# Causal attention: the remainder of the row maxima, while they are split into three parts, is kept in PSUM instead of SBUF

## The chip, the cores and the metric

The kernel runs on one core of a Trainium2 chip. The metric is the device time of one execution in microseconds. The engines are TensorE (PE in the profile; PEld are its weight loads), VectorE (DVE), ScalarE (ACT), GpSimd (POOL), and SP, which here issues DMAs. Each engine works through a queue of its own in order; they wait for each other by semaphores. PSUM is the memory that TensorE writes its products to, SBUF the large memory on the chip.

## What is computed

A transformer block with modulated layer norms, for 4 batches of 1024 rows of 256 columns: causal attention with 16 heads and rotary embedding, then an attention across the batch, then a mixture of experts. The change lies in the causal attention:

```python
q = rope(heads(x @ W_q.T + b_q))
k = rope(heads(x @ W_k.T + b_k))
v = heads(x @ W_v.T + b_v)
scores = jnp.einsum('bhtd,bhsd->bhts', q, k)
causal = jnp.tril(jnp.ones((t, t), dtype=bool))
mask = jnp.where(causal, 0.0, -jnp.inf)
probs = jax.nn.softmax((scores + mask) / jnp.sqrt(jnp.float32(dh)), axis=-1)
out = jnp.einsum('bhts,bhsd->bhtd', probs, v)
```

## The kernel before

The causal attention is the function `attention`. It takes one batch per round, in four rounds; the first three rounds also prepare the next batch, the last does not. A round has four groups of four heads, and a group has twelve steps. q and k are each split into three bf16 parts, and a score is the sum of six products of parts, all in one matmul with 96 rows.

Every score is computed twice. First, ahead of a group, for the row maxima: 48 chunks of up to 512 keys each. TensorE writes a chunk to one of the two banks of `bank_ps` (L666, or L605 in column pieces), and VectorE reduces it to a maximum per row (L996, or L992 with the causal mask) and thereby frees the bank. Then, in the group's own steps, for the exponentials: TensorE writes transposed scores to `st_ps` (L690 puts in the mask, L692 the scores), ACT takes the exponential (L895), and TensorE multiplies with the values (L708). Chunks of the next groups are spread over the steps of the current one; the lists `PLACES` and `chunks_at` set this order, and each engine's queue is written out in it.

The maxima come into the second computation as three more rows of the matmul, so a group's maxima must be there before its first step. They are found like this. VectorE takes the maximum of the chunk maxima and negates it (L1002, `group_maxima`, in step 7). TensorE transposes the 128 x 32 result into the first 128 columns of the bank `misc_ps` (L676, `transpose_maxima`, in step 8). VectorE splits it into three bf16 parts in `mpart`, 32 partitions by 128 columns (`split_maxima`, in step 9): the first part is the rounded value (L1011), the remainder is kept in `mres` (L1012), the second part is the rounded remainder (L1015), and the third is the remainder less the second part (L1016). Then SP sends the three parts by DMA to rows of `qs` (L429). In groups 0 to 2 this is done for the next group; at the end of a round for group 0 of the next batch; and once ahead of the rounds. That makes 16 splits.

`misc_ps` is used in turn for the transposed outputs of a half group, for pieces of the output projection, and for the maxima; the semaphore `misc_read` counts its turns, and TensorE waits for it ahead of the next. `m_split` tells SP that the three parts are there. `hand_over` is a helper that makes VectorE wait until the instructions given to it have completed.

In the first three rounds GpSimd rotates and splits q and k of the next batch, with tensor_tensor instructions of 128 x 1024 elements that read and write SBUF: L512, L515, L520 for the rotation, L524 for the remainders, L529 for the third parts. ACT makes the first and the second parts (L856, L860), between its exponentials.

Of the kernel before, what the change touches and what calls it, by code (L numbers as in the profile page):

```python
# [15 lines left out]
ALU = mybir.AluOpType  # L16
# [3 lines left out]
P = 128  # L20
# [4 lines left out]
NT = T // P  # L25
# [3 lines left out]
J = 4  # L29
# [221 lines left out]
def attention(nc, ins, hold):  # L251
# [4 lines left out]
    with ExitStack() as ctx:  # L256
        sb = lambda name, shape, dt=F32: ctx.enter_context(nc.sbuf_tensor(name, shape, dt))
# [21 lines left out]
        pt = sb("pt", [P, PT_BUFS, J, HALF])  # L279
        mp = sb("mp", [P, J * NT, 2])  # L280
        negm = sb("negm", [P, J * NT])
        mres = sb("mres", [J * NT, P])
        mpart = sb("mpart", [J * NT, MROWS, P], BF16)
        junk = sb("junk", [P, 2, HALF], BF16)
        o_sb = sb("o_sb", [P, HALF])
# [11 lines left out]
        st_ps = ps("st_ps", [P, 2, 2, HALF])  # L297
        o_ps = ps("o_ps", [P, HALF])
        misc_ps = ps("misc_ps", [P, HALF])
        w12_ps = [st_ps[:, n, 0, :].rearrange("p (m d) -> p m d", m=KC) for n in range(2)]  # L300

        fold_in, fold_free = [sem(f"fold_in{n}") for n in range(4)], sem("fold_free")
# [15 lines left out]
        m_ready, m_split, m_in = sem("m_ready"), sem("m_split"), sem("m_in")  # L318
        misc_full, misc_read = sem("misc_full"), sem("misc_read")
# [6 lines left out]
        FREE = 1  # L326
# [609 lines left out]
        def _(dve):  # L936
# [6 lines left out]
            def hand_over(*instructions):  # L943

                for ins in instructions:
                    ins.then_inc(link, 1)
                c.wait(link, len(instructions))
# [57 lines left out]
            def split_maxima(r, g):  # L1005

                dve.wait_ge(misc_full, r.misc_count("maxima", g) + 1)

                if not r.first:
                    dve.wait_ge(m_in, r.batch(16 * MROWS * G, 16 * MROWS * (g if g else G)))  # L1010
                hand_over(nc.vector.tensor_copy(mpart[:, 0, :], misc_ps[0:J * NT, 0:P]))  # L1011
                nc.vector.tensor_tensor(mres[:], misc_ps[0:J * NT, 0:P], mpart[:, 0, :], ALU.subtract)\  # L1012
                    .then_inc(misc_read, 1)
                dve.wait_ge(misc_read, r.misc_count("maxima", g) + (1 + FREE))
                hand_over(nc.vector.tensor_copy(mpart[:, 1, :], mres[:]))  # L1015
                nc.vector.tensor_tensor(mpart[:, 2, :], mres[:], mpart[:, 1, :], ALU.subtract).then_inc(m_split, 1)  # L1016

            def divide_output(r, g, qh):
                dve.wait_ge(misc_full, r.misc_count("output", g, qh) + 1)
# [20 lines left out]
            def one_round(r):  # L1040
                b = r.b
                for place in PLACES:
# [12 lines left out]
                    if g < G:  # L1055
                        if s == 2 and g:
                            divide_output(r, g - 1, 1)
                        if s == 7:
                            divide_output(r, g, 0)
                        if g < G - 1:  # L1060
                            if s == EARLY_STEP - 1:
                                group_maxima(r, g + 1)
                            if s == EARLY_STEP + 1:
                                split_maxima(r, g + 1)
                        elif s == STEPS - 3 and not r.last:
                            group_maxima(r, G)
                        if PIECE_AT.get(place, 0) >= TRANSPOSES:
                            gated(r, PIECE_AT[place] - TRANSPOSES)
                    elif s == 0:
                        if not r.last:  # L1070
                            split_maxima(r, 0)
# [6 lines left out]
            r = Round(0, first=True)  # L1078
# [29 lines left out]
            hand_over(nc.vector.reciprocal(mean_rstd1[:, NT:, 1], mean_rstd1[:, NT:, 1]))  # L1108
            group_maxima(r, G)
            split_maxima(r, 0)  # L1110
            for ch in range(EARLY):
                chunk_maximum(r, (G + 1, ch))
# [826 lines left out]
def build(nc, ins, out):  # L1939
    with ExitStack() as ctx:  # L1940
        sb = lambda name, shape, dt=F32: ctx.enter_context(nc.sbuf_tensor(name, shape, dt))
        dram = lambda name, shape, dt=F32: nc.dram_tensor(name, shape, dt, kind="Internal").ap()
        hold = {
            "mean_rstd1": sb("mean_rstd1", [P, TILES, 2]),
            "ca1_sa": sb("ca1_sa", [P, 2, KC, B]),
            "mod_rows": dram("mod_rows", (4, B, D)),
            "qk_scratch": dram("qk_scratch", (2, 3, D, T), BF16),
            "x2": dram("x2", (B * T, D)),
            "w12": dram("w12", (E * D, D)),
            "b12": dram("b12", (E, D)),  # L1950
            "slots_in": dram("slots_in", (E * CAP, D)),
            "slots_out": dram("slots_out", (E * CAP, D)),
            "out": out,
        }
        prepare(nc, ins, hold)
        attention(nc, ins, hold)
        hold["logits"] = sb("logits", [P, TILES, E])
        hold["order"], hold["sums16"] = sb("order", [P, E]), sb("sums16", [P, 3, P], BF16)
        hold["ident"] = sb("held_ident", [P, P])
        hold["gain"], hold["shift"] = sb("gain", [P, D]), sb("shift", [P, D])  # L1960
        hold["w12_sb"], hold["b12_sb"] = sb("w12_sb", [P, E, KC, D]), sb("held_b12_sb", [P, E, D])
        hold["y_all"] = sb("y_all", [P, TILES, D])
        batch_attention(nc, ins, hold)
        experts(nc, ins, hold)
# [62 lines left out]
```

## Time and profile before

| | us |
|---|---|
| median of three timed runs | 1338.27 (1337.97 to 1342.16) |
| the profiled execution | 1332.88 |
| its span in the profile | 1331.1 |
| TensorE busy | 1003.5 (75%) |
| VectorE busy | 784.3 (59%) |
| ScalarE busy | 564.2 (42%) |
| GpSimd busy | 333.9 (25%) |

The four rounds of the causal attention lie between about 180 and 877 us of the span. The busy shares are means over all stages; in the rounds TensorE is the busiest engine. The granted clock of TensorE is given as a share of full speed: 1.00 is 2.4 GHz, 0.50 is 1.2 GHz.

### The profile page before, as it was taken

The numbers are of one execution on the slowest core, as the hardware profiler recorded it, in microseconds if no ns is written. First come the engines' busy times: TensorE is split into PE (matmuls) and PEld (weight loads), VectorE is DVE, ScalarE is ACT, GpSimd is POOL, SyncE is SP. The second block draws the span as 40 slices with busy tenths as digits, with TensorE's granted clock in tenths as the row PEclk, the third lists the DMA queues.
The fourth block names the chain that finished last, engine by engine and source line by source line (L and its number), as shares of the span: only waits on it lengthen the run. The fifth ranks groups of instructions, "written<-read, shape, count | busy, mean of one in ns | idle before, by whom it ended". The sixth has DMA issues, their size and how long they took to land. (4 is left out here: it accounts for less than half of the span.)

```text
span 1331.1 us, 21593 instructions
## 1 busy us (share of the span) xinstructions
PE 1003.5 (75%) x8303; PEld 603.4 (45%) x8303; DVE 784.3 (59%) x2238; ACT 564.2 (42%) x1017; POOL 333.9 (25%) x194
## 2 busy tenths in 40 slices
PE   2596979979889889898798899928998988604600
PEld 0385844444444444444444444514666666503600
DVE  2281747676775777675767788024676654510287
ACT  0220025456444556354564455714665555301122
POOL 1351001660014630216600110021110000068174
PEclk8797979989999989999999999968999998656955
DMA  4939791027570059150175600053103000173534
GB/s 139 338 129 250 178 138 43 1 73 112 58 119 31 1 131 109 54 96 1 73 111 58 116 2 3 2 145 122 31 18 143 1 1 1 23 142 116 169 114 125
DMA packets 95367, 117.08 MB, mean 88 GB/s; under 512 B 11727, under 2 KB 73000, under 8 KB 95137
## 3 DMA queue, kind: packets, MB, share of 16 engines
q1 hardware_dynamic: 85760, 103.32, 35.5%
q0 software_dynamic: 3072, 6.07, 1.6%
q10 hardware_dynamic: 6432, 6.30, 1.5%
q8 instruction: 66, 1.08, 0.4%
q14 instruction: 37, 0.30, 0.1%
HBM read 81.92 MB, written 35.68 MB: 88 GB/s over the span
## 5 line engine op out<-in xcount | busy, mean ns | idle before, releaser
L895 ACT ACTIVATE pt<-st_ps 128x1024 f32<-128x1024 f32 (+3 forms) x384 | 295.9, 809 | 228.4 <-PE st_ps L692 219.7
L992 DVE CUSTOM_DVE_ANT_0 junk<-bank_ps,tri 128x128 bf16<-128x128 f32 (+3 forms) x512 | 245.2, 487 | 108.3 <-PE bank_ps L666 81.4
L666 PE MATMUL bank_ps<-ks,qs 96*128 96x512 bf16 (+3 forms) x619 | 202.4, 334 | 69.4 <-DVE mp L996 35.7
L996 DVE TENSOR_REDUCE mp<-bank_ps 128x1 f32<-128x512 f32 x256 | 176.6, 690 | 81.1 <-PE bank_ps L666 69.3
L692 PE MATMUL st_ps<-qs,ks 99*128 99x512 bf16 (+3 forms) x768 | 202.8, 331 | 0.9 <-ACT pt L895 0.7
L708 PE MATMUL o_ps<-pt,vp 128*17 128x256 f32 (+3 forms) x3072 | 186.6, 334 | 0.1
L666 PEld LDWEIGHTS bank_ps<-ks,qs 96*128 96x128 bf16 x619 | 65.5, 106 | 174.7 <-DVE mp L996 76.0
L690 PE MATMUL st_ps<-after,ident 128*128 128x128 bf16 x512 | 104.6, 225 | 11.5 <-ACT pt L895 10.6
L708 PEld LDWEIGHTS o_ps<-pt,vp 128*17 128x17 f32 x3072 | 69.3, 98 | 73.0 <-issue 35.3
L564 POOL TENSOR_TENSOR xn<-xn,sw 128x512 f32<-128x512 f32 x16 | 20.2, 1265 | 300.6 <-DVEq L1038 300.6
L692 PEld LDWEIGHTS st_ps<-qs,ks 99*128 99x128 bf16 x768 | 75.3, 100 | 41.2 <-ACT pt L895 2.6
L690 PEld LDWEIGHTS st_ps<-after,ident 128*128 128x128 bf16 x512 | 50.4, 100 | 34.4 <-ACT pt L895 18.5
L640 PE MATMUL bank_ps<-ht,wqk 128*128 128x512 f32 x128 | 61.0, 608 | 2.1 <-DVE mp L996 2.0
L1289 PE MATMUL b_a_ps<-b_h_t,b_w_in 128*128 128x512 f32 x128 | 60.1, 614 | 1.6 <-ACT b_q L1409 0.9
L1497 POOL TENSOR_TENSOR b_hb<-b_h,b_bias_out 128x1024 f32<-128x1024 f32 x8 | 18.8, 2354 | 168.5 <-DVE y_all L1580 131.7
L1791 POOL DMA_INDIRECT slots_in<-y_all,e_to_i x32 | 31.4, 980 | 97.2 <-DVEq L1870 87.8
L512 POOL TENSOR_TENSOR sw<-qk,sin 128x1024 f32<-128x1024 f32 x16 | 37.6, 2355 | 66.1 <-ACT qk L851 59.1
L605 PE MATMUL bank_ps<-ks,qs 96*32 96x512 bf16 (+2 forms) x596 | 54.2, 345 | 0.0
L1884 DVE TENSOR_TENSOR e_res<-e_p_ps,held_b_sb 128x512 f32<-128x512 f32 x16 | 11.1, 691 | 72.2 <-PE e_p_ps L1728 72.2
L1433 ACT ACTIVATE b_pr<-b_s_ps,b_negm 128x128 f32<-128x128 f32 x128 | 45.2, 368 | 16.2 <-DVE b_negm L1564 16.1
L851 ACT ACTIVATE qk<-bank_ps,bqk 128x512 f32<-128x512 f32 x32 | 22.0, 687 | 66.0 <-PE bank_ps L640 66.0
L1719 PE MATMUL e_t_ps<-held_ident,e_rows 128*128 128x128 f32 x64 | 9.9, 310 | 52.5 <-DMA e_rows<-slots_in 52.5
(219 smaller groups left out, 1760.4 us busy)
## 6 DMA issues: line engine op xcount, KB each, us to landing
qk_scratch<-part SPq DMA_DIRECT2D x16, 768.0 KB, 3.8
qs<-qk_scratch SPq DMA_DIRECT2D x96, 128.0 KB, 9.4
ks<-qk_scratch SPq DMA_DIRECT2D x96, 128.0 KB, 9.6
xn<-in_x SPq DMA_DIRECT2D x6, 1024.0 KB, 6.5
pt<-in_w_t SPq DMA_DIRECT2D x5, 1024.0 KB, 14.0
xb<-in_x SPq DMA_DIRECT2D x4, 1024.0 KB, 10.9
x<-xn SPq DMA_DIRECT2D x4, 1024.0 KB, 5.4
b_x<-x SPq DMA_DIRECT2D x32, 128.0 KB, 2.7
```

What stands on the lines that cost most here:

```text
L512: nc.gpsimd.tensor_tensor(sw[:, s % 2, :], qk[:, s, :], sin[:], ALU.mult).then_inc(t2_ready, 1)
L605: last = nc.tensor.matmul(out[part], lhs_t[:, part], rhs, start=start, stop=stop, skip_group_check=True)
L640: last = nc.tensor.matmul(bank, wqk[:, k, s * P:(s + 1) * P], ht[:, k, half * HALF:(half + 1) * HALF], start=(k == 0), stop=(k == KC - 1))
L666: last = nc.tensor.matmul(bank, queries, ks[g][0:SROWS, j, k0:k0 + keys], start=True, stop=True)
L690: nc.tensor.matmul(st_ps[:, h, i, off:off + P], ident16[:], after16[:], start=True, stop=False, skip_group_check=True)
L692: last = nc.tensor.matmul(st_ps[:, h, i, off:HALF], ks[g][0:SROWS + MROWS, j, kb * P:(kb + 1) * P], qs[g][0:SROWS + MROWS, j, qh * HALF + ...
L708: last = nc.tensor.matmul(o_ps[32 * j:32 * j + DH + 1, lo:hi], vp[:, kb, J * g + j, :], pt[:, s % PT_BUFS, j, lo:hi], start=(kb == 0 and p ...
L895: nc.scalar.activation(pt[:, s % PT_BUFS, 2 * h:2 * h + 2, off:HALF], st_ps[:, h, :, off:HALF], ACT.Exp, scale=DH ** -0.5).then_inc(exp_do ...
L992: ins = nc.vector.tensor_tensor_reduce(out=junk[:, turn % 2, 0:keys], in0=bank_ps[:, turn % 2, 0:keys], in1=tri[:, HALF - keys:HALF], scal ...
L996: ins = nc.vector.tensor_reduce(mp[:, row, 1:2], bank_ps[:, turn % 2, 0:keys], AX.X, ALU.max)
L1289: last = nc.tensor.matmul(a_ps[:, m, :], w_in[:, k, first:first + P], h_t[:, k, :], start=(k == 0), stop=(k == KC - 1))
L1433: nc.scalar.activation(pr[k % 3][:, a, :], s_ps[:, a // 2, (a % 2) * P:(a % 2 + 1) * P], ACT.Exp, bias=negm[k % 2][:, a:a + 1], accum_out= ...
```

## The change

The tile `mres` in SBUF goes. In its place stand columns 128 to 255 of `misc_ps` on the first 32 partitions, in the bank that already holds the transposed maxima. The subtraction at L1012 writes there, and the two instructions behind it read it from there. Since the bank is now read to the end of the split, `misc_read` is given after the last instruction and no longer by the first subtraction. The last subtraction is handed over, so VectorE waits for its end, and both semaphores are then raised by updates of VectorE's queue.

```diff
-        mres = sb("mres", [J * NT, P])
...
+        mres = misc_ps[0:J * NT, P:2 * P]
...
                 hand_over(nc.vector.tensor_copy(mpart[:, 0, :], misc_ps[0:J * NT, 0:P]))
-                nc.vector.tensor_tensor(mres[:], misc_ps[0:J * NT, 0:P], mpart[:, 0, :], ALU.subtract)\
-                    .then_inc(misc_read, 1)
-                dve.wait_ge(misc_read, r.misc_count("maxima", g) + (1 + FREE))
-                hand_over(nc.vector.tensor_copy(mpart[:, 1, :], mres[:]))
-                nc.vector.tensor_tensor(mpart[:, 2, :], mres[:], mpart[:, 1, :], ALU.subtract).then_inc(m_split, 1)
+                hand_over(nc.vector.tensor_tensor(mres, misc_ps[0:J * NT, 0:P], mpart[:, 0, :], ALU.subtract))
+                hand_over(nc.vector.tensor_copy(mpart[:, 1, :], mres))
+                hand_over(nc.vector.tensor_tensor(mpart[:, 2, :], mres, mpart[:, 1, :], ALU.subtract))
+                dve.sem_inc(m_split, 1)
+                dve.sem_inc(misc_read, 1)
```

VectorE's queue at the split for group 2 in step 9 of group 1, before (-) and with the change (+); a row is a line, an operation, what it writes and reads, the shape, and the semaphores that it waits for:

```order
-L1012 TENSOR_TENSOR mres<-misc_ps,mpart 32x128 [waits link]
-L1015 CAST mpart<-mres 32x128 [waits misc_read]
-L1016 TENSOR_TENSOR mpart<-mres,mpart 32x128 [waits link]
-L996 TENSOR_REDUCE mp<-bank_ps 128x1 [waits bank_for_dve]
+L1012 TENSOR_TENSOR misc_ps<-misc_ps,mpart 32x128 [waits link]
+L1013 CAST mpart<-misc_ps 32x128 [waits link]
+L1014 TENSOR_TENSOR mpart<-misc_ps,mpart 32x128 [waits link]
+L996 TENSOR_REDUCE mp<-bank_ps 128x1 [waits link,bank_for_dve]
```

No instruction changes its place; what moved is the remainder, from `mres` to `misc_ps`, and L996 behind the split waits for one semaphore more.

## Rows read from the trace of the kernel before

**Rows 1.** The tile mpart: line, engine, operation, count: ns min/median/max, first and last start, form.
```profile
L1011 DVE CAST mpart<-misc_ps x16: 273/274/279, 166.7 to 831.4; 32x128 bf16<-32x128 f32 x16
L1012 DVE TENSOR_TENSOR mres<-misc_ps,mpart x16: 278/279/279, 167.0 to 831.7; 32x128 f32<-32x128 f32 x16
L1015 DVE CAST mpart<-mres x16: 214/214/1701, 167.3 to 832.0; 32x128 bf16<-32x128 f32 x16
L1016 DVE TENSOR_TENSOR mpart<-mres,mpart x16: 278/280/2111, 167.6 to 832.2; 32x128 bf16<-32x128 f32 x16
```

**Rows 2.** Timeline, round 0, group 1: start, us, engine, line, instruction [idle before <- releaser].
```profile
282.76 2.13 POOL L529 TENSOR_TENSOR part<-qk,part 128x1024 bf16<-128x1024 f32 x1
...
283.06 0.28 DVE L1012 TENSOR_TENSOR mres<-misc_ps,mpart 32x128 f32<-32x128 f32 x1
...
283.37 1.60 DVE L1015 CAST mpart<-mres 32x128 bf16<-32x128 f32 x1
...
284.85 2.13 POOL L524 TENSOR_TENSOR qk<-qk,part 128x1024 f32<-128x1024 f32 x1
285.01 2.11 DVE L1016 TENSOR_TENSOR mpart<-mres,mpart 32x128 bf16<-32x128 f32 x1
...
287.05 0.67 DVE L996 TENSOR_REDUCE mp<-bank_ps 128x1 f32<-128x512 f32 x1
...
287.78 0.61 PE L666 MATMUL bank_ps<-ks,qs 96*128 96x512 bf16 x1 [3.91 <-DVE mp L996]
```

**Rows 3.** TensorE's waits from 195 to 878 us: total us, times, longest us.
```profile
PE bank_ps L666 <- DVE mp L996: 35.7, 42, 3.9
PE bank_ps L666 <- DVE mp L992: 13.1, 21, 1.4
```

**Rows 4.** Stretches of round 0: us, busy us (instructions) by engine, clock, DMA share, GB/s.
```profile
274.00:284.00 10.00, 8.47 (x95) 4.11 (x94) 8.89 (x28) 7.62 (x10) 5.65 (x3) 1.00 0.01 3
284.00:288.00 4.00, 0.22 (x1) 0.10 (x1) 3.96 (x4) 1.81 (x3) 4.00 (x3) 0.78 0.00 0
288.00:293.00 5.00, 5.00 (x52) 2.64 (x55) 3.02 (x12) 1.71 (x3) 3.23 (x3) 0.50 0.63 225
```

**Rows 5.** Stretches from L676 of group 1 to that of group 2, four rounds.
```profile
core 0: us, PE busy (x) PEld busy (x) DVE busy (x) ACT busy (x) POOL busy (x), PEclk, DMA share, GB/s
279.92:317.38 37.46, 31.78 (x359) 15.83 (x355) 29.68 (x83) 22.38 (x30) 15.53 (x8) 0.91 0.56 123
463.19:501.12 37.93, 32.24 (x360) 16.04 (x357) 29.70 (x83) 22.39 (x30) 15.54 (x8) 0.91 0.54 121
646.90:683.53 36.63, 30.95 (x359) 15.54 (x355) 29.69 (x83) 22.38 (x30) 15.54 (x8) 0.95 0.57 127
799.01:831.05 32.04, 29.59 (x360) 14.85 (x356) 26.23 (x83) 18.61 (x26) 0.00 (x0) 1.00 0.01 3
```

**Rows 6.** Timeline of the same split in the last round.
```profile
802.62 0.28 DVE L1016 TENSOR_TENSOR mpart<-mres,mpart 32x128 bf16<-32x128 f32 x1
...
802.83 0.67 DVE L996 TENSOR_REDUCE mp<-bank_ps 128x1 f32<-128x512 f32 x1
...
803.56 0.39 PE L666 MATMUL bank_ps<-ks,qs 96*128 96x512 bf16 x1 [0.60 <-DVE mp L996]
```

**Rows 7.** The tile o_ps, as in rows 1, VectorE alone.
```profile
L938 DVE MEMSET o_ps<- x1: 485/485/485, 25.0 to 25.0; 128x512 f32 x1
```

**Rows 8.** Timeline of VectorE, behind a hand-over with one semaphore update.
```profile
276.53 0.21 DVE L1002 TENSOR_REDUCE negm<-mp 128x32 f32<-128x64 f32 x1
276.89 0.01 DVE L960 LOAD_MASK_SELECT sw<-sw  x1 [0.15 <-DVE negm L1002]
```

**Rows 9.** Timeline, round 0: behind the split of group 1, then of group 3.
```profile
229.65 0.69 DVE L996 TENSOR_REDUCE mp<-bank_ps 128x1 f32<-128x512 f32 x1 [1.06 <-PE bank_ps L666]
...
322.93 0.29 DVE L992 CUSTOM_DVE_ANT_0 junk<-bank_ps,tri 128x128 bf16<-128x128 f32 x1 [4.07 <-PE bank_ps L666]
...
323.22 0.23 PE L690 MATMUL st_ps<-after,ident 128*128 128x128 bf16 x1 [0.33 <-DMA qs<-mpart]
```

**Rows 10.** Timeline of ACT in round 0, behind the split of group 2.
```profile
290.97 0.38 ACT L895 ACTIVATE pt<-st_ps 128x256 f32<-128x256 f32 x1 [5.16 <-PE st_ps L692]
```

## Prediction

> **What bounds the kernel now.** I read the trace from the operation outwards: first the four instructions of one split of the maxima by their durations, then the ones whose duration is out of line, then what runs beside them and who waits behind them, then the same place in a round where nothing runs beside them. [rows 1] are the four instructions, 16 times each. The two that touch PSUM (L1011, L1012) never leave 273 to 279 ns. The two that touch only SBUF (L1015, L1016) have medians of 214 and 280 ns, but maxima of 1701 and 2111 ns. Three of the sixteen splits are long, all at the same place: group 2's split, in step 9 of group 1, in the first three rounds. The long ones of L1015 took 1603, 1699 and 1701 ns, of L1016 2111, 2111 and 2109 ns.
>
> [rows 2] are the first of the three. GpSimd (POOL) goes through its subtractions on qk and part back to back, 2.13 us each. L1015 begins at 283.37 and ends at 284.97, just after the POOL instruction that started at 282.76 has ended; L1016 begins at 285.01, while the next POOL instruction (from 284.85) runs, and again ends with it. L1012, which reads PSUM and one SBUF tile, ran at 283.06 under that first POOL instruction in its usual 0.28 us. So an instruction with SBUF alone on both sides waits for the running GpSimd instruction, and the ones with a PSUM input don't.
>
> Who waits for that: VectorE's queue. Behind the split stands L996, the maximum of a score chunk; it frees one of two PSUM banks. It starts at 287.05, and TensorE, which needs that bank at 283.87, starts its matmul at 287.78 after 3.91 us of idling [rows 2]. In the whole of the rounds no wait of TensorE but the three of 3.9 us comes near: the next is 1.4 us [rows 3]. Then a second cost follows. The granted clock was 1.00 before the stall, and 0.50 from 288 to 293 us, that is 1.2 in place of 2.4 GHz, while TensorE is busy for 5.00 of 5.00 us [rows 4]. TensorE is what the rounds hang on there, at half speed.
>
> **What the three collisions cost.** The last round has the same group, the same chunks and the same split, but no GpSimd work beside it. [rows 5] time the stretch from one transpose of maxima to the next (L676 in step 8 of group 1 to L676 in step 8 of group 2): 37.46, 37.93 and 36.63 us in rounds 0 to 2, at clocks of 0.91, 0.91 and 0.95, and 32.04 us in the last, at 1.00. The differences are 5.42, 5.89 and 4.59 us, together 15.90. Does that belong to the collision, and not to the ACT and POOL work that the last round lacks? In the last round L996 follows at 802.83 and TensorE restarts at 803.56 after 0.60 us [rows 6]. So the stall itself is 3.91 - 0.60 = 3.3 us, and 2.1, 2.6 and 1.3 us are left for the clock. A clock of 0.91 over 37.46 us means 0.09 x 37.46 / 0.5 = 6.7 us at half speed, which loses at most 3.4 us; at 0.95, 3.7 us and at most 1.8. The remainders lie within, so nothing is left over for the other work. I take 15.9 us as what goes if the split doesn't wait.
>
> **What the change costs.** It removes an SBUF tile and a semaphore update, moves no instruction, and changes three forms. (1) The subtraction at L1012 now writes PSUM. The trace has one VectorE write to PSUM, a memset of 512 columns in 485 ns [rows 7]; a 128-column instruction that writes SBUF takes 279. I keep 279, as the row nearest in size and operation; the ends are 214 (the shortest of the four) and twice that, 558. (2) The second cast reads PSUM instead of SBUF: L1011 is that very form, 274 against 214, so +0.06 us. (3) The last subtraction reads PSUM and SBUF: L1012's 279 against 280, nothing. (4) VectorE waits for the end of the last subtraction, and then sends two semaphore updates from its queue. Before, L996 began 0.07 us before L1016 had ended (802.62 + 0.28 against 802.83, [rows 6]). A wait with one update behind it cost 0.15 us at L1002 (276.74 to 276.89, [rows 8]). With a second update I take 0.20, so 0.27 us in all. A split that has work queued behind it therefore costs VectorE 0.33 us more.
>
> The Trainium skill (VectorE: DVE Perf Modes, "The DRAIN you can't avoid") says that in a chain of VectorE instructions a semaphore after each costs nothing extra. The overlapped start in [rows 6] and the 0.15 us in [rows 8] differ from that; by the rule the sum would lose the 0.27 us per split, and the forecast would be about 2.4 us lower. The same page ("Rules for kernel authors") advises copying from PSUM to SBUF first where many operations follow, which speaks against this change; the trace has that price as 274 against 214 ns, 1.0 us over 16 splits, and by the rule alone the kernel would only lose that.
>
> Where the 0.33 us lies on the path: nine splits have VectorE work right behind them (the one ahead of the rounds, the three colliding ones, the three at the ends of rounds 0 to 2, and groups 1 and 2 of the last round), and TensorE waits for VectorE's banks in these places, as in [rows 6]. I charge all nine: 3.0 us. In the splits of group 1 (rounds 0 to 2) VectorE then idles for 1.06 us, in those of group 3 for 4.07 [rows 9]: its delay is covered there. But at group 3 something else is late: the row DMAs land just before TensorE's first score matmul of the group, which waits 0.33 us for them [rows 9]. SP issues them on m_split, which now comes 0.14 us later (0.06 for the cast, and half of the 0.15 above for the wait and the first update); three times that is 0.4 us. The last round's group 3 has no GpSimd or parts traffic, and I charge nothing. Together 3.4 us.
>
> misc_read, too, comes some 0.8 us later; the next user of that bank is the output transpose four steps on, and twelve steps take 32 us or more [rows 5], so nobody waits. SP gets to its parts-to-scratch DMAs 3 us earlier in the three colliding places; they then wait for GpSimd's third parts.
>
> **What is late next.** With TensorE restarting at about 284.9 instead of 287.8, the rest of groups 1 and 2 moves up by some 5 us. ACT idles 5.16 us at 290.97 for TensorE's scores [rows 10], so its four copies have room. GpSimd's own series runs back to back to 291.2 whatever VectorE does; the second-part copy at the start of group 2 needs the result that is there at 284.85 + 2.13 = 286.98 [rows 2], and would be reached at about 287.5. That is a margin of half a microsecond; missing it would cost a few tenths, and ACT has slack to take it. TensorE is then left with a wait of about 0.9 us (0.60 + 0.33), and waits up to 1.4 us stand in the rounds elsewhere without a drop like that in [rows 4].
>
> **Sum.** 15.9 - 3.4 = 12.5 us. The profiled execution took 1332.88 us (span 1331.1); its successor should take 1320.4. The median of the timed runs is 5.4 us above the profiled one, and I subtract the same 12.5: 1338.27 - 12.5 = 1325.8 us. Its own range is 1322.4 (no cost at all) to 1329.2 (the PSUM write at 558 ns, in the nine and the three places charged above: 3.4 us more).
>
> **Rivals.**
> *Only the stall goes.* The clock falls all the same, since a wait of 0.9 us and a burst remain, or ACT and GpSimd set the pace next. Gained is then VectorE's waiting alone: (1603 + 1699 + 1701 - 3 x 214) + (2111 + 2111 + 2109 - 3 x 280) = 9.85 us, less 3.4: 1331.8. For it: the margin of 0.5 us above. Against it: the last round, with its 0.60 us wait, keeps 1.00 [rows 5, 6]. 14%.
> *It doesn't do what it says.* The last subtraction still has an SBUF input, mpart, and waits for GpSimd. It would start at 283.7 and end at about 285.2 instead of 287.12: 1.9 us in three places, less 3.4, and some of the clock: about 1335. Against it: L1012, with the same operands, at 283.06 in [rows 2]. 6%.
> *The timed runs don't have the collisions.* They need VectorE and GpSimd to be in that phase; the 5.4 us between profile and median say that the two aren't the same run. Then only the 3.4 us remain: 1341.7, within 0.3%. Against it: it struck in all three rounds in which GpSimd works there. 9%.
> *Slower.* The mechanism is the PSUM write at L1012, read and written in one bank, in all sixteen splits; twelve of them are charged above. With the collisions gone as forecast, it decides above 15.9 / 12 = 1.3 us more per split, four times the 0.33. With the collisions absent from the timed runs, as in the rival above, 0.35 us per split would do for 0.3%: at 0.61 (the write doubled) it is 12 x 0.61 = 7.3 us, 1345.6. Against it: the 485 ns of a write four times as wide [rows 7]. 5%.
>
> **How the numbers follow.** The forecast has 66%. Range: 1321 to 1333 takes in it and the first rival, 80%, and leaves out the rest. About 0.3% (4 us) is what a measurement can tell from no change. Faster by more: 66 + 14 + 6 = 86%; within: 9%; slower: 5%.
>
> **What would show it.** Right: the second cast and the last subtraction at 274 and 279 ns in all sixteen, with no maximum above 0.6 us; TensorE's wait at that bank 0.8 to 1.0 us instead of 3.9; a clock of 1.00 over the stretches of [rows 5], and these at 32.4 us or a little above. Wrong: a last subtraction of 1 us and more in those three places (second rival); the short wait with the clock at 0.50 behind it (first); the same stretches, but a longer span elsewhere, which would be a collision moved to another VectorE instruction.

## The result and the profile after

The changed kernel took 1330.13 us (median of 6 runs, 1324.33 to 1333.61) against 1338.56 for the kernel before in the same comparison; the ratio is 0.993, with a 95% interval of 0.9907 to 0.9953. In a second comparison it took 1326.81 us (5 runs) against 1338.54: 0.9921 (0.9907 to 0.9936). The forecast was 1325.8 in a range of 1321 to 1333. Direction and mechanism came as forecast; the gain was 8.4 and 11.7 us in place of 12.5.

The tile mpart in the changed kernel (line, engine, operation, count: ns min/median/max, first and last start, form) answers to [rows 1]:

```profile
L1011 DVE CAST mpart<-misc_ps x16: 273/274/280, 166.8 to 823.2; 32x128 bf16<-32x128 f32 x16
L1012 DVE TENSOR_TENSOR misc_ps<-misc_ps,mpart x16: 286/287/288, 167.2 to 823.6; 32x128 f32<-32x128 f32 x16
L1013 DVE CAST mpart<-misc_ps x16: 278/278/279, 167.5 to 823.9; 32x128 bf16<-32x128 f32 x16
L1014 DVE TENSOR_TENSOR mpart<-misc_ps,mpart x16: 278/278/279, 167.8 to 824.2; 32x128 bf16<-32x128 f32 x16
```

None of the sixteen splits is long any more. The write to PSUM costs 287 ns, 8 more than the 279 that I took; the other two forms cost within 5 ns of what L1011 and L1012 had shown.

The same place as [rows 2], group 2's split in round 0, on the timeline of the changed kernel (start, us, engine, line, instruction [idle before <- releaser]):

```profile
283.12 2.12 POOL L529 TENSOR_TENSOR part<-qk,part 128x1024 bf16<-128x1024 f32 x1
...
283.64 0.28 DVE L1013 CAST mpart<-misc_ps 32x128 bf16<-32x128 f32 x1
...
283.95 0.28 DVE L1014 TENSOR_TENSOR mpart<-misc_ps,mpart 32x128 bf16<-32x128 f32 x1
...
284.47 0.69 DVE L996 TENSOR_REDUCE mp<-bank_ps 128x1 f32<-128x512 f32 x1 [0.24 <-DVE mpart L1014]
...
285.21 2.13 POOL L524 TENSOR_TENSOR qk<-qk,part 128x1024 f32<-128x1024 f32 x1
...
285.22 0.39 PE L666 MATMUL bank_ps<-ks,qs 96*128 96x512 bf16 x1 [1.00 <-DVE mp L996]
```

GpSimd is in the middle of an instruction, and both VectorE instructions run through beside it; in rounds 1 and 2, too, L529 runs during both. TensorE waits 1.00 us for the bank where it waited 3.91. L996 now stands 0.24 us behind the end of L1014; that is the added wait.

The stretches of [rows 5], from one transpose of maxima to the next in rounds 0 to 3, in the changed kernel (us, busy us and instructions of PE, PEld, DVE, ACT, POOL, then the clock, DMA share, GB/s):

```profile
280.27:312.71 32.44, 29.59 (x359) 14.83 (x355) 26.40 (x83) 22.38 (x30) 15.48 (x8) 1.00 0.64 143
460.66:493.60 32.94, 29.76 (x359) 14.84 (x355) 26.48 (x83) 22.38 (x30) 15.49 (x8) 1.00 0.62 139
639.82:672.26 32.44, 29.59 (x359) 14.85 (x355) 26.40 (x83) 22.38 (x30) 15.49 (x8) 1.00 0.64 143
790.48:822.92 32.44, 29.58 (x359) 14.83 (x355) 26.40 (x83) 18.61 (x26) 0.00 (x0) 1.00 0.01 3
```

37.46, 37.93 and 36.63 us have become 32.44, 32.94 and 32.44, with the clock at 1.00 throughout: 5.02 + 4.99 + 4.19 = 14.2 us. Two of them take as long as the last round's, which has no GpSimd work. So the control of [rows 5] was a fair one: the other work of ACT and GpSimd costs nothing there. The last round's own stretch grew from 32.04 to 32.44; that is what one split pays.

The whole, divided at the first and the last transpose of maxima, in both kernels, two profiled executions each. First the kernel before, then its second execution, then the changed kernel, then its second one, columns as above; of each the rounds, and then all that lies behind:

```profile
166.42:831.05 664.63, 580.74 (x5740) 297.51 (x5740) 466.82 (x1409) 342.55 (x458) 176.10 (x83) 0.97 0.40 67
831.05:1331.06 500.01, 307.01 (x1964) 214.45 (x1960) 238.09 (x634) 197.27 (x528) 120.97 (x90) 0.80 0.27 77
```
```profile
165.49:832.83 667.34, 580.58 (x5739) 297.93 (x5740) 467.15 (x1409) 342.55 (x458) 176.12 (x83) 0.97 0.39 66
832.83:1336.90 504.07, 311.56 (x1964) 217.98 (x1960) 238.65 (x634) 197.06 (x528) 120.57 (x90) 0.79 0.27 76
```
```profile
166.54:822.92 656.38, 576.09 (x5739) 295.99 (x5739) 458.72 (x1409) 342.57 (x458) 175.93 (x83) 0.98 0.40 67
822.92:1330.19 507.27, 314.09 (x1964) 219.38 (x1960) 238.53 (x634) 197.30 (x528) 120.72 (x90) 0.79 0.26 76
```
```profile
167.91:822.53 654.62, 574.95 (x5740) 295.05 (x5741) 458.83 (x1409) 342.56 (x458) 175.92 (x83) 0.99 0.40 68
822.53:1327.53 505.00, 312.04 (x1964) 218.22 (x1960) 238.64 (x634) 197.37 (x528) 120.74 (x90) 0.79 0.27 76
```

The rounds lose 8 to 13 us, from 664.6 and 667.3 to 656.4 and 654.6. What lies behind begins with the last split and holds nothing else that the change touches. It takes 500.0 and 504.1 us before, and 507.3 and 505.0 after. The profile that I worked from had the short one.

### The profile page after: what moved, and what is told of

It is laid out like the page before. It is cut to its first block and busy times, and to the rows that moved or that the text cites. A ratio compares the mean times of both kernels' runs of the same rounds, so it can differ in the third digit from the quotient of the medians.

```text
span 1330.2 us, 21625 instructions
## 1 busy us (share of the span) xinstructions
PE 1004.4 (76%) x8303; PEld 606.1 (46%) x8303; DVE 776.6 (58%) x2238; ACT 564.2 (42%) x1017; POOL 333.5 (25%) x194
## 5 line engine op out<-in xcount | busy, mean ns | idle before, releaser
L996 DVE TENSOR_REDUCE mp<-bank_ps 128x1 f32<-128x512 f32 x256 | 176.8, 691 | 79.3 <-PE bank_ps L666 65.2
L708 PE MATMUL o_ps<-pt,vp 128*17 128x256 f32 (+3 forms) x3072 | 183.6, 329 | 0.2
## 6 DMA issues: line engine op xcount, KB each, us to landing
pt<-in_w_t SPq DMA_DIRECT2D x5, 1024.0 KB, 15.9
```

What stands on the lines that cost most here:

```text
L708: last = nc.tensor.matmul(o_ps[32 * j:32 * j + DH + 1, lo:hi], vp[:, kb, J * g + j, :], pt[:, s % PT_BUFS, j, lo:hi], start=(kb == 0 and p ...
L996: ins = nc.vector.tensor_reduce(mp[:, row, 1:2], bank_ps[:, turn % 2, 0:keys], AX.X, ALU.max)
```

## The experiments

**The changed kernel again.** No edit; a second profile and five more timed runs.

> The changed kernel once more, for a second profile. If the missing part of the forecast gain (8.4 of 12.5 us came) goes to low clock that falls in other places from one execution to the next, the three stretches from the maxima of group 1 to those of group 2 are again 32.4 to 33.0 us, the rounds up to the last transpose of maxima again end about 8 us or more earlier than before, and the low clock behind them lies elsewhere than in the first profile; timed runs spread over some 9 us (1324 to 1333). If instead the added waits cost more than charged, the time is near 1330 in every run, and the profile shows the loss in the same places.

1326.81 us, five runs from 1325.42 to 1329.68, a narrower spread than the 9 us expected. The stretches were 32.44, 32.92 and 32.44 us, and the rounds 10.0 us shorter than in the first profile of before (above). The half clock lay elsewhere. After the first 35 us of the rounds, the first profile of the changed kernel has it in two places: behind a wait of 1.79 us for a bank, while VectorE does the norm of the next batch in round 1, and behind the wait for the split at the end of round 2. The second profile has it in neither, but in another place, in round 0. Here is the wait at the end of round 2, in the kernel before and then in the first profile of the changed kernel, and the stretch of low clock behind the latter:

```profile
735.45 0.23 PE L666 MATMUL bank_ps<-ks,qs 96*128 96x128 bf16 x1 [1.28 <-DVE mp L996]
```
```profile
724.82 0.23 PE L666 MATMUL bank_ps<-ks,qs 96*128 96x128 bf16 x1 [1.68 <-DVE mp L996]
```
```profile
725.80:729.20 3.40, 3.40 (x9) 2.69 (x8) 0.69 (x1) 0.00 (x0) 0.46 (x1) 0.50 0.02 3
```

That wait at the end of a round was 1.28 us before; the split's added time makes it 1.68. In the two profiles of the changed kernel it occurs six times, once with the clock at 0.50 behind it. And here is the place in round 0 of the second profile, behind a wait that the change does not lengthen (1.10 us in both kernels):

```profile
208.59 0.23 PE L666 MATMUL bank_ps<-ks,qs 96*128 96x128 bf16 x1 [1.10 <-DVE mp L996]
```
```profile
208.80:212.20 3.40, 3.40 (x28) 2.01 (x28) 2.28 (x10) 0.33 (x2) 0.00 (x0) 0.50 0.02 5
```

From the first transpose of maxima to the next, that profile takes 57.89 us, the first one 56.50. So the rest of the forecast went in two ways: to the added wait, and to low clock that one execution has and another doesn't.

**Before, again.** No edit; a second profile of the kernel before.

> The kernel before, once more, for a second profile. Its first profiled execution (1332.88 us) lay 5 us below the median of its timed runs (1338.5). If the stage behind the rounds has more or less low clock from one execution to the next whatever the kernel, this one has the three long splits again and 664 to 665 us from the first to the last transpose of the maxima, and where its time is near 1338, the stretch behind that takes 504 to 508 us in place of 500. If the changed kernel itself made that stage longer (505 to 507 us in its two profiles), the stretch is 500 us here again.

This one took 1338.73 us. The three long splits are there again (L1015 1608, 1693 and 1708 ns; L1016 2109 to 2110). The rounds took 667.34, 2.3 more than the upper end of what was expected (the third stretch was 37.50 and not 36.63, and other places of the rounds took longer), and the stage behind 504.07, as expected of an execution near the median. Over the ten profiled executions of this study, whose kernels differ behind the rounds in that one split at most, that stage took 499.8 to 500.3 us five times and 504.1 to 507.3 five times, and the kernel before is in both groups. What decides it was not found; that the changed kernel has the long one in both of its profiles may be chance.

**GpSimd's instructions shortened.** The kernel before, with the remainder still in SBUF. In the rounds GpSimd computes the remainders and third parts of 128 of the 1024 columns, and leaves the other columns out:

```diff
-                nc.gpsimd.tensor_tensor(qk[:, s, :], qk[:, s, :], part[:, s, 0, :], ALU.subtract).then_inc(r1_ready, 1)
+                nc.gpsimd.tensor_tensor(qk[:, s, 0:P], qk[:, s, 0:P], part[:, s, 0, 0:P], ALU.subtract).then_inc(r1_ready, 1)
...
-                nc.gpsimd.tensor_tensor(part[:, s, 2, :], qk[:, s, :], part[:, s, 1, :], ALU.subtract)\
+                cols = slice(0, T if r.first else P)
+                nc.gpsimd.tensor_tensor(part[:, s, 2, cols], qk[:, s, cols], part[:, s, 1, cols], ALU.subtract)\
```

> The kernel before, with the remainder still in SBUF, but GpSimd's remainders and third parts of the rounds are computed for 128 of 1024 columns only (part of the computation is left out). If the SBUF-only instructions wait for the GpSimd instruction that is running, L1015 and L1016 stay below 0.7 us in the three places (GpSimd's instructions now take 0.3 to 0.5 us), TensorE's 3.9 us waits and the low clock behind them go, the stretches are about 32.0 to 32.3 us, and the time is 12 to 16 us below the kernel before. Rival: the two instructions are long for another reason (what they read, their place in the queue): maxima of 1.7 and 2.1 us stay, and the time is within 3 us of before.

1320.54 us, ratio 0.9866 (0.9849 to 0.9882): 18.0 us below before, where 12 to 16 were expected. Its rounds took 651.7 us, 12.9 and 15.6 less than in the two profiles of before; what makes up the rest was not found. The two SBUF-only instructions, the first stretch, and one of the three places on the timeline:

```profile
L1016 DVE CAST mpart<-mres x16: 214/214/216, 168.3 to 820.0; 32x128 bf16<-32x128 f32 x16
L1017 DVE TENSOR_TENSOR mpart<-mres,mpart x16: 279/280/540, 168.6 to 820.3; 32x128 bf16<-32x128 f32 x16
```
```profile
279.89:312.18 32.29, 29.59 (x359) 14.85 (x356) 26.49 (x83) 22.38 (x30) 3.67 (x8) 1.00 0.68 148
```
```profile
463.62 0.43 POOL L530 TENSOR_TENSOR part<-qk,part 128x128 bf16<-128x128 f32 x1 [1.62 <-ACT part L861]
463.65 0.54 DVE L1017 TENSOR_TENSOR mpart<-mres,mpart 32x128 bf16<-32x128 f32 x1
```

With the change left out and GpSimd's instructions short, the long ones are gone, and with them the long wait and the low clock behind it. What is left of the waiting fits: in the three places the subtraction took 444, 539 and 540 ns in place of 280, beside a GpSimd instruction that now takes 0.43 us. So they were long because GpSimd's instructions were running, and for no reason of their own. This kernel, too, has low clock in two other places of the rounds (from 387 and from 551 us); low clock there does not need the wait that the change adds.

**The two halves apart.** The remainder is computed twice, into PSUM and into SBUF; in the first kernel the cast reads the SBUF copy, in the second the subtraction does:

```diff
+        mres_sb = sb("mres_sb", [J * NT, P])
...
-                hand_over(nc.vector.tensor_tensor(mres, misc_ps[0:J * NT, 0:P], mpart[:, 0, :], ALU.subtract))
-                hand_over(nc.vector.tensor_copy(mpart[:, 1, :], mres))
+                hand_over(nc.vector.tensor_tensor(mres, misc_ps[0:J * NT, 0:P], mpart[:, 0, :], ALU.subtract),
+                          nc.vector.tensor_tensor(mres_sb[:], misc_ps[0:J * NT, 0:P], mpart[:, 0, :], ALU.subtract))
+                hand_over(nc.vector.tensor_copy(mpart[:, 1, :], mres_sb[:]))
```
```diff
-                hand_over(nc.vector.tensor_tensor(mpart[:, 2, :], mres, mpart[:, 1, :], ALU.subtract))
+                hand_over(nc.vector.tensor_tensor(mpart[:, 2, :], mres_sb[:], mpart[:, 1, :], ALU.subtract))
```

> The changed kernel with the remainder computed twice, into PSUM and into SBUF (0.28 us more per split): the cast reads the SBUF copy, the last subtraction reads PSUM. If an SBUF-to-SBUF cast alone waits for the GpSimd instruction that is running, the cast in the three places lasts 1.1 to 1.5 us in place of 0.21, the last subtraction 0.28, and TensorE waits about 2.3 us; rounds from first to last transpose 6 to 12 us longer than in the changed kernel, depending on whether the clock falls behind waits of that length. Rival: the cast was only long because it was queued with the subtraction; 0.21 us everywhere.

> The same with the other half: the cast reads PSUM, the last subtraction reads the SBUF copy and mpart, so that both of its inputs are in SBUF. If a subtraction with two SBUF inputs waits by itself, it lasts 0.9 to 1.4 us in the three places in place of 0.28, and the cast 0.28; TensorE waits about 2.2 us. Rival: with the cast out of the way the subtraction runs in 0.28 us everywhere, and the time is that of the changed kernel plus 12 x 0.28 = 3.4 us.

1336.69 us (0.997 to 1.002 of before) and 1336.83 us (0.9963 to 1.0012). The tile mpart with the cast from SBUF, then with the subtraction from SBUF:

```profile
L1015 DVE CAST mpart<-mres_sb x16: 214/216/1505, 168.6 to 836.4; 32x128 bf16<-32x128 f32 x16
L1016 DVE TENSOR_TENSOR mpart<-misc_ps,mpart x16: 277/279/280, 168.9 to 836.6; 32x128 bf16<-32x128 f32 x16
```
```profile
L1015 DVE CAST mpart<-misc_ps x16: 277/278/279, 168.4 to 831.9; 32x128 bf16<-32x128 f32 x16
L1016 DVE TENSOR_TENSOR mpart<-mres_sb,mpart x16: 278/279/1257, 168.8 to 832.2; 32x128 bf16<-32x128 f32 x16
```

Each waits by itself, and the one that reads PSUM never does; the subtraction reads mpart in SBUF too, so one SBUF input does not make it wait. This is what the Trainium skill says (SBUF — State Buffer, "Who interferes with whom"): a VectorE instruction with two SBUF inputs contends with a GpSimd instruction that reads SBUF, one with at most one SBUF input and outside the two-port modes does not, and a cast in a two-port mode or GpSimd, whichever issues first, keeps the shared ports for its whole instruction while the other is blocked. The 1.50 and 1.25 us agree.

With either half alone, and the extra subtraction of these two kernels in every split, the time is not distinguishable from before. Each half still shortens the three stretches, to 35.1 to 35.2 us with the cast in SBUF and to 33.6 to 34.9 with the subtraction; what either would be worth without the extra subtraction was not measured. TensorE waits 2.41 and 2.17 us in these kernels, and here is a second thing to see: that wait in rounds 0 and 1 of the kernel with the subtraction in SBUF, and its three stretches:

```profile
286.36 0.39 PE L667 MATMUL bank_ps<-ks,qs 96*128 96x512 bf16 x1 [2.17 <-DVE mp L997]
```
```profile
468.21 0.39 PE L667 MATMUL bank_ps<-ks,qs 96*128 96x512 bf16 x1 [2.17 <-DVE mp L997]
```
```profile
280.25:313.85 33.60, 29.59 (x360) 14.85 (x357) 27.58 (x84) 22.39 (x30) 15.51 (x8) 1.00 0.62 137
462.09:496.98 34.89, 30.95 (x360) 15.69 (x357) 27.70 (x84) 22.39 (x30) 15.53 (x8) 0.95 0.56 129
646.28:681.16 34.88, 30.94 (x359) 15.74 (x356) 27.61 (x84) 22.39 (x30) 15.51 (x8) 0.95 0.59 134
```

The waits are the same, 2.17 us; once the clock stays at 1.00, twice it falls, for 1.3 us more. The rounds with the cast in SBUF took 667.7 us, 11.4 and 13.1 above the two profiles of the changed kernel, at and over the end of what was expected; the extra subtraction lengthens the waits at the ends of rounds as well, to 1.80 us, and two of the three have half clock behind them.

**The stall put back without GpSimd.** The changed kernel with the last subtraction repeated in the three splits, nine times and four times:

```diff
+                if g == 2 and not r.last:
+                    for _ in range(9):
+                        hand_over(nc.vector.tensor_tensor(mpart[:, 2, :], mres, mpart[:, 1, :], ALU.subtract))
                 dve.sem_inc(m_split, 1)
```

> The changed kernel with nine repeats of the last subtraction (0.31 us each, 2.8 us in all) in the three splits of group 2 in rounds 0 to 2, with no wait for GpSimd in it. If what the collision cost was VectorE's delay and the clock that TensorE loses after waiting for it, TensorE again waits 3.7 to 3.9 us in these places, the clock again falls to half behind them, and the stretches take 36.5 to 38 us again: 4 to 5.5 us each more than in the changed kernel, of which only 2.8 are the repeats; the time is 12 to 15 us above the changed kernel. Rival: the half clock had to do with GpSimd's work or with the DMAs there; then only 2.8 us each come back, stretches of 35.3 us and 8.4 us in all.

> The changed kernel with four repeats of the last subtraction (1.25 us in all) in the three places. TensorE waits 2.2 to 2.3 us there. If the clock falls only behind the long wait, the stretches are 33.7 us, that is 32.44 + 1.25, and the time is 3 to 4 us above the changed kernel. If it falls behind this wait too, they are 35 to 36 us, and the time is 8 to 11 us above it.

1339.87 us with nine, 13.1 above the changed kernel in the same comparison, and 1.0013 (0.9996 to 1.0029) of the kernel before: all of the gain is gone again, as expected. With four, 1333.8 us (0.9948 to 0.9995 of before). The wait on the timeline of the kernel with nine, its three stretches, and the first stretch of the one with four:

```profile
288.48 0.61 PE L666 MATMUL bank_ps<-ks,qs 96*128 96x512 bf16 x1 [3.81 <-DVE mp L996]
```
```profile
280.71:317.24 36.53, 30.95 (x359) 15.53 (x356) 29.05 (x92) 22.38 (x30) 15.50 (x8) 0.95 0.57 127
464.82:501.36 36.54, 30.95 (x360) 15.57 (x357) 29.05 (x92) 22.39 (x30) 15.49 (x8) 0.95 0.57 129
647.10:684.66 37.56, 31.98 (x359) 16.02 (x355) 29.05 (x92) 22.38 (x30) 15.49 (x8) 0.91 0.55 125
```
```profile
280.67:315.66 34.99, 30.96 (x359) 15.73 (x355) 27.56 (x87) 22.37 (x30) 15.49 (x8) 0.95 0.60 133
```

Nine repeats are 2.8 us of VectorE, and the stretches grew by 4.1, 3.6 and 5.1. The rest is the clock: 0.95 and 0.91 in place of 1.00. GpSimd's work is the same as in the changed kernel, where the clock stayed at 1.00. So the second cost of the collision belongs to TensorE's waiting, and not to GpSimd or the DMAs. With four repeats (1.25 us), the stretch takes 2.55 us more, so already a wait of 2.26 us had the half clock behind it, in all three places: the second of the two expectations held for the stretches (35 to 36; 34.99 is at its edge). The time is 7.0 and 3.7 us above the two medians of the changed kernel, less than the 8 to 11 expected.

**Without the added wait.** In the changed kernel, the last subtraction raises `misc_read` itself, and SP waits for that:

```diff
-                hand_over(nc.vector.tensor_tensor(mpart[:, 2, :], mres, mpart[:, 1, :], ALU.subtract))
-                dve.sem_inc(m_split, 1)
-                dve.sem_inc(misc_read, 1)
+                nc.vector.tensor_tensor(mpart[:, 2, :], mres, mpart[:, 1, :], ALU.subtract).then_inc(misc_read, 1)
...
-                c.wait(m_split)
+                sp.wait_ge(misc_read, r.misc_count("maxima", g) + (1 + FREE))
```

> The changed kernel without the wait for the last subtraction: that instruction raises misc_read itself, and SP waits for misc_read in place of m_split. If the last wait and the two updates cost what the profile of after suggests (0.41 us per split against before, of which 0.07 are the two instructions on PSUM), the restart of TensorE comes about 0.3 us earlier in each of the places where VectorE has work behind the split: the stretches from group 1 to group 2 take 32.1 instead of 32.45 us, the wait at the end of a round 1.3 to 1.4 instead of 1.68 us, and the time is 3 to 4 us below the changed kernel (12 splits on the path). Rival: the wait is hidden, time equal to the changed kernel within 1 us.

1322.1 us (1318.08 to 1326.35), 0.9888 of before (0.9869 to 0.9908), and 4.7 us below the changed kernel in the same comparison, where 3 to 4 were expected. Its first and last stretch, and the wait at the end of round 2:

```profile
279.27:311.46 32.19, 29.59 (x359) 14.87 (x355) 26.40 (x83) 22.38 (x30) 15.49 (x8) 1.00 0.65 144
784.37:816.47 32.10, 29.59 (x359) 14.85 (x356) 26.32 (x83) 18.61 (x26) 0.00 (x0) 1.00 0.01 3
```
```profile
720.74 0.23 PE L666 MATMUL bank_ps<-ks,qs 96*128 96x128 bf16 x1 [1.35 <-DVE mp L996]
```

32.04 before, 32.10 here, 32.44 in the changed kernel: of the 0.40 us that a split pays, 0.06 are the forms on PSUM and 0.34 the wait with its two updates. The wait at the end of the round is 1.35 us instead of 1.68, and between 200 us and the last split the clock never falls. The rounds took 650.6 us, 14.0 less than in the first profile of before, and 4.0 less than in the second profile of the changed kernel; 1.4 of these 4.0 are the low clock in round 0 that this execution did not have. So not all of the 4.7 us belongs to the wait: nine places at 0.34 are 3.1. This version is faster than the kernel before, and its median is below that of the changed kernel.

## Why the prediction was right, and by how much it was off

**The cause** held in every step: SBUF-only instructions wait for the running GpSimd instruction, VectorE's queue stands behind them, TensorE waits, and its clock falls. Shortening GpSimd's instructions removed it, and a stall that does not wait for GpSimd brought all of it back.

**The three collisions.** Forecast was 15.9 us less 0.33 for each of the three splits, 14.9; 14.2 came. Against the second profile of before, whose stretches were 37.40, 37.93 and 37.50, it is 15.0.

**The costs of the forms.** 0.06 for the cast was right, and the PSUM write near enough (287 ns for 279). The step that failed is the wait and its two updates: I took 0.27 us from the hand-over at L1002, and it measured 0.34. Over the nine places that is 0.6 us. (The prediction also says that the change removes a semaphore update. By the diff it adds two; the sum has them right, since this term counts both.) That all of it lies on the path was right: 0.4 us at the ends of the rounds (1.28 to 1.68) and in the last round's stretch. The charge of 0.14 us on the row DMAs of group 3 can't be seen; the stretches from that split to the next differ by more than that between two executions of one kernel. The rule on chained instructions that I weighed (the Trainium skill, VectorE: DVE Perf Modes, "The DRAIN you can't avoid") would have had the wait cost nothing; 0.34 us speaks against it here, for the wait and its two updates together, which were not measured apart.

**What the sum left out** is larger. It let the clock stand wherever no collision was. The two places with low clock in the first profile of the changed kernel cost 1.8 and 1.7 us there, the waits ahead of them included: from the end of round 0 to the next transpose 42.14 us against 40.36 in the second profile, and from the end of round 2 36.09 against 34.40. The first pair:

```profile
361.28:403.42 42.14, 35.46 (x301) 18.09 (x301) 28.92 (x91) 20.23 (x26) 7.78 (x5) 0.96 0.56 117
```
```profile
363.89:404.25 40.36, 33.96 (x302) 17.22 (x303) 28.92 (x91) 20.12 (x26) 7.59 (x5) 1.00 0.63 122
```

Without them its rounds would be 11.7 us shorter than in the first profile of before, and those of the second profile, without its place in round 0, 11.4, where 12.5 was forecast. And the stage behind the rounds was 5 to 7 us longer than in the profile that I worked from; part of that is in any comparison of medians, as the second profile of before shows. I noted that the profiled execution lay 5.4 us below the median and subtracted from the median, but did not ask where the 5.4 us were.

**The rivals.** *Only the stall goes*: no, the clock stays at 1.00 behind the wait of 1.00 us in all three places, in both profiles. By its time alone the first comparison could not tell: its 1330.13 us is nearer to the 1331.8 of this rival than to the forecast 1325.8. *It doesn't do what it says*: no, L1014 is 278 to 279 ns sixteen times. *The timed runs don't have the collisions*: no, their medians fell by 8.4 and 11.7 us. *Slower*: no, a write to PSUM costs 8 ns more than one to SBUF.

**What was late next.** The margin at the second-part copy held: in round 0 GpSimd's result is there at 287.34 us, and ACT begins the copy at 287.91. The row DMAs are late in another place than the sum has them. The second stretch, 32.94 and 32.92 us, is 0.5 longer than the other two in both profiles of the changed kernel, with a wait of 0.3 us for the row DMAs at the start of group 2 in each; this is the first profile:

```profile
469.80 0.23 PE L690 MATMUL st_ps<-after,ident 128*128 128x128 bf16 x1 [0.33 <-DMA qs<-mpart]
```

The last of the three rows there lands 3.9 us after its issue, in round 0 after 1.9. Without the added wait the DMA wait in that place is gone, and the second stretch takes 32.10. I did not settle the rest.

## What to carry to other kernels

Where a small VectorE instruction has a maximum far above its median, look at what GpSimd runs at that moment: an operand kept in PSUM took a subtraction with a second SBUF operand, and a cast, out of that wait for 0.06 us per split here. Price a wait of TensorE with the clock behind it: in this kernel waits of 2.2 us and more mostly cost another 1.3 us and more. Let the last instruction raise the semaphore itself, instead of waiting for it and raising it from the queue: that kernel was another 4.7 us faster here, some 3 of it by this (0.34 us in nine places).

## What was not expected of the hardware

The same wait of TensorE, 2.17 us in the same place of the program, had full clock behind it in one round and half clock in two. Counted over all ten profiled executions, from 36 us behind the first transpose of maxima to the last transpose, the clock fell to half during or within 2.5 us behind 5 of 149 waits of TensorE of 1.0 to 1.4 us, 3 of 12 of 1.7 us, 5 of 7 of 1.8 to 1.9, 3 of 4 of 2.1 to 2.2, and all 15 of 2.25 us and more. So the cost of a stall between these sizes is not one number, and an execution that avoids it once may not the next time. It also means that the 0.4 us added to the waits at the ends of rounds (1.28 to 1.68) may cost more than 0.4. And of two executions of the same kernel, one took 500.0 and the other 504.1 us in a stage that no experiment touched beyond its first split, with clocks of 0.80 and 0.79 over it: a single profile is a poor base for a difference of a few microseconds.
